# Attention scores as 32-row matmul tiles, operand stacks copied inside SBUF, four elementwise operations moved to GpSimd

## Chip, cores and metric

One core of a Trainium2 chip runs the whole program. The metric is the device time of one execution in microseconds (us); lower is better. Several executions are timed, one of them is also profiled.

## What is computed

A cross-attention block and a gated feed-forward block, each behind a layer norm and with a residual add, for 8 sequences ("batches") of 128 tokens with 512 features. The attention has 16 heads; each head has 4 channels m, and each channel has a depth of 8, so that 16 x 4 x 8 = 512.

```python
qh, kh, vh = proj(layernorm(x)), proj(ctx), proj(ctx)        # (b, h, s, d=8, m=4)
qh, kh, vh = (t + 0.1 * amp * einsum('bhsdi,hij->bhsdj', t, interference) for t in (qh, kh, vh))
scores  = einsum('bhqdm,bhkdm->bhqkm', qh, kh) / sqrt(8)     # one 128 x 128 matrix per head and m
weights = softmax(scores, axis=3)                            # over the keys k
out     = einsum('bhqkm,bhkdm->bhqdm', weights, vh)
x = x + out @ Wo.T + bo
x = x + (silu(ln(x) @ Wg.T) * (ln(x) @ Wu.T)) @ Wd.T         # width 1376
```

## The kernel before

Everything is float32. To use TensorE's faster fp32r format without losing precision, each operand of a large product is split in a high part (a rounded copy, made by ScalarE) and a low part (the rest, made by VectorE), and three products are added: high x high, high x low, low x high. A projection of one batch is thus 12 matmuls of 128 x 512.

**Stage one, attention (to about 365 us).** The program is one loop over steps g that every engine walks in the same order, its own instructions only. `plan()` says at which step each job stands. A job is a small chain over engines, for instance `("proj", KW, b)` (key projection of batch b on TensorE, bias added by VectorE into `kq`) or `("stack", KW, b)`. In the loop one step is one head; 16 steps are one batch. A step has, on TensorE:

- pass A (line 804): the scores of the head, queries on the partitions, 128 x 512 (4 channels m side by side). VectorE reduces them to a negated maximum over the keys (line 642).
- pass B (lines 892 and 894), 12 steps later (`LAG_B`): the scores again, transposed, plus, by a second matmul, the negated maximum. ScalarE takes the exponential into `PT` (line 550).
- the weighted sum over the keys (line 911), `LAG_V` = 14 steps behind: 4 matmuls of 32 output rows each, one for each m, that run in four 32-column tiles of the array. Three heads make one "region" of PSUM that ScalarE copies out (line 559).

Because the four channels of a head are separate 8-deep products, the moving operand is made **block-diagonal**: `Kst`/`Qst` hold a batch's operand with 96 rows (4 channels x 3 parts x 8), and GpSimd multiplies it with a mask (line 421), four times for each four heads, into `Kbd`/`Qbd`, so that one 96-row matmul with 512 columns gives all four channels.

The **stack** job puts `kq`, transposed and split, into that 96-row form. As rows have to change partitions, SyncE's DMA queue writes three pieces of 256 KB to DRAM (`stack_scratch`, line 332), waits for them, and reads 768 KB back as 96 rows of 8 KB (line 344). The first score matmul of batch b waits for these loads.

The jobs of batch b+1 that prepare operands (`OPERANDS`: norm, split_ctx, proj_k, xT, stack_k, proj_q, stack_q, proj_v) and those of batch b-1 that finish its result (`RESULTS`: norm_out, oT, out, norm2, x2T) stand between the heads of batch b. "shift" transposes the maxima for pass B. In TensorE's queue everything is in program order, and so it is in SyncE's DMA queue.

**Stage two, feed-forward (from about 365 us).** 22 blocks of 36 matmuls of 128 x 512; this stage is not touched by the change.

Of the kernel before, what the change touches and what calls it, by code (L numbers as in the profile page):

```python
# [44 lines left out]
RESULTS = dict(shift_0=9, shift_1=18, 
               norm_out_0=27, norm_out_1=31, oT=33, out=34, norm2=35, x2T=38)

PREPARE = dict(weights_v=-4, proj_v=-3, bias_v=-4, split_wo=-4, biasT=-4, bias_out=-1, batch_1=2)

WEIGHTS = dict(load=115, split=(120, 124, 129))  # L50

BLOCKS = dict(gate=(16, 20), up=(17, 22), split=25)


def plan():
# [17 lines left out]
    for b in range(B):  # L73
        t = H * (b - 1)
        late = PREPARE["batch_1"] if b == 1 else 0
        if b:
            place(t + OPERANDS["norm"], "norm", b)
            place(t + late + OPERANDS["split_ctx"], "split_ctx", b)
            place(t + late + OPERANDS["proj_k"], "proj", KW, b)
            place(t + late + OPERANDS["xT"], "xT", b)  # L80
            place(t + late + OPERANDS["stack_k"], "stack", KW, b)
            place(t + late + OPERANDS["proj_q"], "proj", QW, b)
            place(t + late + OPERANDS["stack_q"], "stack", QW, b)
# [1 line left out]
        t += H
        place(t + RESULTS["shift_0"], "shift", b, 0)
        place(t + RESULTS["shift_1"], "shift", b, 1)
# [891 lines left out]
```

## Time and profile before

| | us |
|---|---|
| median of 3 runs (538.07 to 539.70) | 539.28 |
| span of the profiled execution | 540.6 |
| first score matmul of batch 0 | 46.9 |
| first score matmul of batch 1 | 75.9 |
| time from one batch to the next after that | 37.9 |
| last job of the attention stage (x2T of batch 7) ends | 365.6 |

TensorE is busy for 94% of the span. Busy times of an engine count its instructions alone; a matmul's row gives the time to its modelled end, so that pipelined matmuls overlap and the distance between two starts is what one costs. "PEclk" is the share of TensorE's full clock that was granted.

### The profile page before, as it was taken

The numbers are of one execution on the slowest core, as the hardware profiler recorded it, in microseconds if no ns is written. First come the engines' busy times: TensorE is split into PE (matmuls) and PEld (weight loads), VectorE is DVE, ScalarE is ACT, GpSimd is POOL, SyncE is SP. The second block draws the span as 40 slices with busy tenths as digits, with TensorE's granted clock in tenths as the row PEclk, the third lists the DMA queues.
The fourth block names the chain that finished last, engine by engine and source line by source line (L and its number), as shares of the span: only waits on it lengthen the run. The fifth ranks groups of instructions, "written<-read, shape, count | busy, mean of one in ns | idle before, by whom it ended". The sixth has DMA issues, their size and how long they took to land.

```text
span 540.6 us, 7992 instructions
## 1 busy us (share of the span) xinstructions
PE 509.9 (94%) x2940; PEld 348.8 (65%) x2940; DVE 278.8 (52%) x495; ACT 189.1 (35%) x405; POOL 194.3 (36%) x287
## 2 busy tenths in 40 slices
PE   4787779999999999999999999999999999999997
PEld 4774446465565565565664645478888878888885
DVE  3664824665656575666656487344454424222223
ACT  2341324534444445334345366513333311111110
POOL 3017553754846657656746585200000000000000
PEclk9898989999999999999999999999999999999999
DMA  7363633614706617426327057407525004000002
GB/s 232 138 186 87 173 101 86 175 52 136 196 21 176 157 41 202 109 78 184 91 85 209 20 161 267 118 21 255 160 72 149 32 1 149 8 0 1 1 1 78
DMA packets 65830, 59.58 MB, mean 110 GB/s; under 512 B 4896, under 2 KB 54048, under 8 KB 64256
## 3 DMA queue, kind: packets, MB, share of 16 engines
q1 hardware_dynamic: 65792, 59.07, 38.1%
q8 instruction: 24, 0.39, 0.3%
q14 instruction: 14, 0.11, 0.1%
HBM read 38.09 MB, written 20.97 MB: 109 GB/s over the span
## 4 chain that ended last, share of the span: by engine, by line
PE 83%; issue 5%; DMA 5%; DVE 3%; ACT 2%; SPq 1%; POOL 1%; POOLq 0%; ACTq 0%
PE PS L774 37%; PE PS L925 11%; PE PS L894 9%; PE PS L804 8%; PE PS L911 7%; PE PS L892 5%; DMA Qst<-stack_scratch 2%; DMA stack_scratch<-kqL 2%; PE PS L866 1%; PE PS L857 1%; PE PS L822 1%; DMA bcol<-in_bv_dram 1%; ACT reg L559 1%; DVE WL L602 1%; PE PS L874 1%
## 5 line engine op out<-in xcount | busy, mean ns | idle before, releaser
L421 POOL TENSOR_SCALAR Qbd<-Qst,mask 96x512 fp32r<-96x512 f32 x128 | 92.4, 736 | 67.5 <-PE PS L894 67.5
L642 DVE TENSOR_REDUCE mx<-PS 128x4 f32<-128x512 f32 x128 | 87.0, 688 | 41.4 <-PE PS L804 39.0
L550 ACT ACTIVATE PT<-PS 128x512 f32<-128x512 f32 x128 | 76.3, 596 | 76.8 <-PE PS L894 75.0
L421 POOL TENSOR_SCALAR Kbd<-Kst,mask 96x512 fp32r<-96x512 f32 x128 | 89.0, 710 | 30.9 <-DMA Kst<-stack_scratch 25.3
L804 PE MATMUL PS<-Kbd,Qst 96*128 96x512 f32 x128 | 63.5, 500 | 8.7 <-DMA Qst<-stack_scratch 6.1
L894 PE MATMUL PS<-nmbd,sel 64*128 64x512 f32 x128 | 63.6, 497 | 0.0
L892 PE MATMUL PS<-Qbd,Kst 96*128 96x512 f32 x128 | 55.8, 436 | 0.0
L911 PE MATMUL PS<-PT,Vpad 128*32 128x128 f32 x1024 | 54.5, 286 | 0.2 <-ACT PT L550 0.2
L894 PEld LDWEIGHTS PS<-nmbd,sel 64*128 64x128 f32 x128 | 23.5, 184 | 39.4 <-issue 39.4
L626 DVE SCALAR_TENSOR_TENSOR hu<-th,PS 128x512 f32<-128x512 f32 (+1 forms) x22 | 15.1, 686 | 62.4 <-ACT th L471 62.4
L804 PEld LDWEIGHTS PS<-Kbd,Qst 96*128 96x128 f32 x128 | 23.9, 188 | 34.7 <-issue 16.0
L911 PEld LDWEIGHTS PS<-PT,Vpad 128*32 128x32 f32 x1024 | 20.3, 108 | 31.1 <-issue 29.2
L471 ACT ACTIVATE th<-PS 128x512 f32<-128x512 f32 (+1 forms) x22 | 13.1, 597 | 68.5 <-PE PS L774 66.0
L458 ACT ACTIVATE hH<-hf 128x512 fp32r<-128x512 f32 (+1 forms) x22 | 13.9, 632 | 63.0 <-DVE hf L631 63.0
L774 PE MATMUL PS<-x2H,uH 128*128 128x512 f32 (+1 forms) x88 | 34.4, 391 | 0.0
L774 PE MATMUL PS<-x2H,gH 128*128 128x512 f32 (+1 forms) x88 | 34.4, 391 | 0.0
L774 PE MATMUL PS<-x2H,gL 128*128 128x512 f32 (+1 forms) x88 | 34.3, 390 | 0.0
L774 PE MATMUL PS<-x2L,uH 128*128 128x512 f32 (+1 forms) x88 | 34.3, 390 | 0.0
L774 PE MATMUL PS<-x2H,uL 128*128 128x512 f32 (+1 forms) x88 | 34.3, 390 | 0.0
L774 PE MATMUL PS<-x2L,gH 128*128 128x512 f32 (+1 forms) x88 | 34.3, 389 | 0.0
L925 PE MATMUL PS<-dH,hH 128*128 128x512 f32 (+1 forms) x88 | 34.3, 389 | 0.0
L925 PE MATMUL PS<-dL,hH 128*128 128x512 f32 (+1 forms) x88 | 34.3, 389 | 0.0
(111 smaller groups left out, 841.4 us busy)
## 6 DMA issues: line engine op xcount, KB each, us to landing
stack_scratch<-kqH SPq DMA_DIRECT2D x32, 256.0 KB, 2.8
Kst<-stack_scratch SPq DMA_DIRECT2D x8, 768.0 KB, 5.3
Qst<-stack_scratch SPq DMA_DIRECT2D x8, 768.0 KB, 5.8
stack_scratch<-kqL SPq DMA_DIRECT2D x16, 256.0 KB, 3.0
fin<-in_WgT_dram SPq DMA_DIRECT2D x10, 256.0 KB, 3.3
fin<-in_WuT_dram SPq DMA_DIRECT2D x10, 256.0 KB, 3.8
fin<-in_WdT_dram SPq DMA_DIRECT2D x10, 256.0 KB, 4.0
xin<-in_x_dram SPq DMA_DIRECT2D x8, 256.0 KB, 2.9
```

Source lines behind the costliest of these rows:

```text
L421: pool.tensor_scalar(bd[q % 2][:, :, m, :], st[b % ring][:, GH * u:GH * u + GH, :].bitcast(F32), mask96[:, m:m + 1], 1.0, ALU.mult, ALU.mu ...
L458: act.activation(hH[n % 2][0:mj, :], hf[0:mj, :], ACT.Copy).then_inc(hH_ready, 1)
L471: act.activation(th[0:mj, :], PS[0:mj, n % 2, :], ACT.Tanh, scale=0.5).then_inc(th_ready, 1)
L550: act.activation(PT[e % PTN][:, :, :], PS[:, 2 + e % 2, :].rearrange("p (m t) -> p m t", m=M), ACT.Exp, scale=DK ** -0.5).then_inc(exp_rea ...
L626: dve.scalar_tensor_tensor(out=hu[0:mj, :], in0=th[0:mj, :], scalar=1.0, in1=PS[0:mj, n % 2, :], op0=ALU.add, op1=ALU.mult).then_inc(hu_re ...
L642: dve.tensor_reduce(mx[:, :, h], PS[:, g % 2, :].rearrange("p (m t) -> p m t", m=M), AX.X, ALU.max, negate=True).then_inc(max_ready, 1)
L774: last = pe.matmul(out_, lhs(l, i), rhs(r, i), start=(k == 0), stop=(k == 3 * n - 1))
L804: pe.matmul(PS[:, g % 2, :], Qst[b % 2][:, h, :], Kbd[g // GH % 2][:, h % GH].rearrange("p m t -> p (m t)"), start=True, stop=True).then_i ...
L892: pe.matmul(PS[:, 2 + e % 2, :], Kst[b % KST][:, h, :], Qbd[e // GH % 2][:, h % GH].rearrange("p m t -> p (m t)"), start=True, stop=False)
L894: pe.matmul(PS[:, 2 + e % 2, :], sel[:, h % HALF, :], nmbd[e // HALF % 2][:, :, :].rearrange("p m t -> p (m t)"), start=False, stop=True). ...
L911: last = pe.matmul(PS[32 * m:32 * m + 32, 4 + rg % 2, 0:S], Vpad[b % 2][:, h, m, :], PT[v % PTN][:, m, :], start=(i == 0), stop=(h == regi ...
L925: last = pe.matmul(PS[:, 4 + t, :], a[n % 2][0:mj, t * S:t * S + S], c[j][0:mj, :], start=(j == 0 and k == 0), stop=(j == FB - 1 and k == 2))
```

## The change

Four parts that belong together:

1. **Scores as 32-row tiles.** A step is now a *pair* of heads (8 steps a batch, `PAIRS`). `Kst` and `Qst` have 128 rows: channel m at rows 32m to 32m+31, of which 24 hold the three parts. Each head and channel is a matmul of its own with 24 rows (pass A) or 26 rows (pass B) and 128 columns, at row tile 32m of the array. A pair has 16 of them. Channels 0 and 1 write one PSUM bank, channels 2 and 3 another, so each pass is made in two halves, and the second half waits for the first (`a_half`, `b_half`). Pass A no longer alternates between two banks: it needs both, so that pass A of a pair waits for both maxima of the pair before.
2. **No block-diagonal operands.** The masks and GpSimd's 256 multiplications go. The negated maximum is two more rows (24 and 25) of the query stack against rows of ones in the key stack, set once by memsets on GpSimd. "shift" is now made four times a batch, and its result is copied into these rows by two small DMAs.
3. **Stacks SBUF to SBUF.** A stack job is 12 DMAs of 64 KB on SyncE's queue, each from 128 partitions (512 B of each) to 8 partitions (8 KB into each), and no round trip through DRAM. Key and query stacks have three buffers each.
4. **Four operations from VectorE to GpSimd**, once a batch: the low part of the context (`cL`), the normalized `xin`, `xres + bob`, and the second norm's `on`.

The weighted sum is made for three heads at a time (`regions`), and the steps of all jobs are laid out anew for 8 steps a batch.

```diff
+SLOT = 32
+RROWS = PARTS * DK
+SROWS = RROWS + 2
+LAGP = 5
+RING = 3
+PTN = 4
-OPERANDS = dict(norm=-3, split_ctx=-1, proj_k=1, xT=1, stack_k=3, proj_q=5, stack_q=8, proj_v=15)
+OPERANDS = dict(norm=-2, split_ctx=-1, proj_k=2, xT=2, stack_k=3, proj_q=4, stack_q=5, proj_v=6)
...
# SyncE, job "stack"
-                        own = scr[w, b % 2]
+                        r = b % RING
+                        st = (Kst, Qst)[w][r]
...
                         for part, src in enumerate(((kqH, kqL, kqH), (kqH, kqH, kqL))[w]):
-                            sp.dma_start(own[:, part].rearrange("m d h t -> (d h) m t"),
-                                         src[w][:, :, :].bitcast(F32)).then_inc(stack_written[w], 16)
-                        sp.wait_ge(stack_written[w], 16 * PARTS * (b + 1))
...
-                        sp.dma_start((Kst, Qst)[w][b % ring][:, :, :].rearrange("p h t -> p (h t)").bitcast(F32),
-                                     own.rearrange("m s d h t -> (m s d) (h t)")).then_inc(stack_in[w][b % ring], 16)
+                            for m in range(M):
+                                r0 = SLOT * m + DK * part
+                                sp.dma_start(st[r0:r0 + DK, :, :].bitcast(F32),
+                                             src[w][:, m, :].bitcast(F32)).then_inc(stack_in[w][r], 16)
+                    if j[0] == "shift":
...
+                        for p in range(2):
+                            sp.dma_start(Qst[j[1] % RING][RROWS + p:P:SLOT, 4 * u:4 * u + 4, :].bitcast(F32),
+                                         nmT[q % 2][4 * M * p:4 * M * (p + 1), :].bitcast(F32)).then_inc(nm_in[q % 2], 16)
...
# GpSimd
-                for m in range(M):
-                    pool.tensor_scalar(bd[q % 2][:, :, m, :], st[b % ring][:, GH * u:GH * u + GH, :].bitcast(F32),
-                                       mask96[:, m:m + 1], 1.0, ALU.mult, ALU.mult).then_inc(bd_built[w], 1)
...
+                    if j[0] == "split_ctx":
+                        pool.wait_ge(act_done, ACTED[j])
+                        pool.tensor_tensor(cL[:, :, :], cin[:, :, :], cH[:, :, :].bitcast(F32), ALU.subtract
+                                           ).then_inc(low_ctx, 1)
...
# VectorE, each pair
+                    for k in range(2):
+                        dve.tensor_reduce(mx[:, 2 * k:2 * k + 2, 2 * i:2 * i + 2],
+                                          PS[:, k, :].rearrange("p (m h t) -> p m h t", m=2, h=2),
+                                          AX.X, ALU.max, negate=True).then_inc(max_ready, 1)
...
# TensorE, each pair: scores(g); pass B has the same form with K, Q exchanged, SROWS rows and banks 2 and 3
+                    since(pe, max_ready, 2 * g)
...
+                for half in range(2):
+                    if first:
+                        Q, K = Qst[b % RING], Kst[b % RING]
+                        if half:
+                            pe.wait_ge(a_half, g + 1)
+                        for h in range(2):
+                            for bank in range(2):
+                                r0 = SLOT * (2 * bank + half)
+                                last = pe.matmul(PS[:, bank, (2 * half + h) * S:(2 * half + h + 1) * S],
+                                                 Q[r0:r0 + RROWS, 2 * i + h, :], K[r0:r0 + RROWS, 2 * i + h, :],
+                                                 start=True, stop=True, tile_position=(r0, 0))
+                        last.then_inc((a_half, a_ready)[half], 1)
```

The order of instructions, first on SyncE's DMA queue, in the middle of the run, from a batch's key stack to its query stack, before (`stack_scratch` is in DRAM; `kqH` and `kqL` are the high and low parts):

```order
L332 DMA stack_scratch<-kqH 128x4x128 [waits dve_done]
L332 DMA stack_scratch<-kqL 128x4x128
L332 DMA stack_scratch<-kqH 128x4x128
L344 DMA Kst<-stack_scratch 96x2048 [waits kbd_built,b_ready,stack_written0]
L357 DMA x_scratch<-oTH 512x1x128 [waits dve_done]
L357 DMA x_scratch<-oTL 512x1x128
L332 DMA stack_scratch<-kqH 128x4x128 [waits dve_done]
L332 DMA stack_scratch<-kqH 128x4x128
L332 DMA stack_scratch<-kqL 128x4x128
L344 DMA Qst<-stack_scratch 96x2048 [waits qbd_built,a_ready,stack_written1]
L323 DMA cin<-in_ctxT_dram 128x4x128 [waits low_ctx]
```

The same place of the same queue now (`nmT` holds the transposed maxima of four heads):

```order
L333 DMA xin<-in_x_dram 128x512 [waits job_ready]
L347 DMA Kst<-kqH 8x16x128 [waits b_ready,dve_done]
L347 DMA Kst<-kqH 8x16x128 x3
L347 DMA Kst<-kqL 8x16x128 x4
L347 DMA Kst<-kqH 8x16x128 x4
L354 DMA Qst<-nmT 4x4x128 [waits act_done]
L354 DMA Qst<-nmT 4x4x128
L347 DMA Qst<-kqH 8x16x128 [waits b_ready,dve_done]
L347 DMA Qst<-kqH 8x16x128 x7
L347 DMA Qst<-kqL 8x16x128 x4
L354 DMA Qst<-nmT 4x4x128 [waits act_done]
```

Eight DMAs have become 24, none of which waits for another, and small copies of maxima stand between and behind the two stacks.

On TensorE, in the middle of the run, two heads of the loop before, around the transposes of x2T (`on`):

```order
L804 MATMUL PS<-Kbd,Qst 128x512 [waits max_ready]
L874 MATMUL PS<-ident,on 128x128 [waits x2n_ready,dve_done]
L874 MATMUL PS<-ident,on 128x128 x3
L892 MATMUL PS<-Qbd,Kst 128x512 [waits exp_ready]
L894 MATMUL PS<-nmbd,sel 128x512
L911 MATMUL PS<-PT,Vpad 32x128 [waits exp_ready]
L911 MATMUL PS<-PT,Vpad 32x128 x3
L804 MATMUL PS<-Kbd,Qst 128x512 [waits max_ready]
```

TensorE now, one pair (step 3 of a batch) from its scores to the transposes of the key stack (`kq`):

```order
L800 MATMUL PS<-Kst,Qst 128x128 [waits exp_ready,nm_in1,max_ready]
L800 MATMUL PS<-Kst,Qst 128x128 x3
L811 MATMUL PS<-Qst,Kst 128x128 x4
L800 MATMUL PS<-Kst,Qst 128x128 [waits a_half]
L800 MATMUL PS<-Kst,Qst 128x128 x3
L811 MATMUL PS<-Qst,Kst 128x128 [waits b_half]
L811 MATMUL PS<-Qst,Kst 128x128 x3
L830 MATMUL PS<-PT,Vpad 32x128 [waits exp_ready,reg_ready]
L830 MATMUL PS<-PT,Vpad 32x128 x3
L885 MATMUL PS<-ident,kq 128x128 [waits dve_done]
L885 MATMUL PS<-ident,kq 128x128 x3
```

Six wide matmuls of two heads have become sixteen narrow ones, all scores stand ahead of a step's jobs, and they wait for the maxima (`max_ready`), the exponentials (`exp_ready`) and the copied maxima (`nm_in`) together.

## Rows read from the trace of the kernel before

**Rows 1.** The page, its first line.
```profile
span 540.6 us, 7992 instructions
```
**Rows 2.** The chain that ended last, start us, length us, what; "out" of two batches.
```profile
190.97 0.44 PE PS L870 x4
191.41 2.79 PE PS L774 x12
...
229.38 2.78 PE PS L774 x12
```
**Rows 3.** Busy time of each engine over one batch of the loop.
```profile
191.41:229.38 37.97, 37.65 (x254) 22.48 (x253) 23.86 (x45) 16.68 (x39) 23.29 (x35) 1.00 0.46 125
```
**Rows 4.** The timeline of TensorE: start us, length us; one head, then the next.
```profile
201.81 0.50 PE L804 MATMUL PS<-Kbd,Qst 96*128 96x512 f32 x1
202.14 0.40 PE L892 MATMUL PS<-Qbd,Kst 96*128 96x512 f32 x1
202.47 0.49 PE L894 MATMUL PS<-nmbd,sel 64*128 64x512 f32 x1
202.89 0.43 PE L911 MATMUL PS<-PT,Vpad 128*32 128x128 f32 x8
203.25 0.50 PE L804 MATMUL PS<-Kbd,Qst 96*128 96x512 f32 x1
```
**Rows 5.** Groups by line: count, busy us, mean ns, idle before.
```profile
L421 POOL TENSOR_SCALAR Qbd<-Qst,mask 96x512 fp32r<-96x512 f32 x128 | 92.4, 736 | 67.5 <-PE PS L894 67.5
L642 DVE TENSOR_REDUCE mx<-PS 128x4 f32<-128x512 f32 x128 | 87.0, 688 | 41.4 <-PE PS L804 39.0
L747 DVE TENSOR_TENSOR nm<-mx,nm 128x32 fp32r<-128x32 f32 x16 | 8.1, 508 | 0.5
```
**Rows 6.** Groups by line: the longest and shortest of the four moved operations.
```profile
L683 DVE TENSOR_SCALAR xin<-xin,mv,rstd 128x512 f32<-128x512 f32 x8 | 6.9, 863 | 0.0
L730 DVE TENSOR_SCALAR on<-xres,mv,rstd 128x512 f32<-128x512 f32 x8 | 5.1, 641 | 1.7 <-POOL rstd L430 1.3
```
**Rows 7.** The timeline of SyncE's DMA queue: start and length of an issue.
```profile
27.67 0.37 SPq L332 DMA_DIRECT2D stack_scratch<-kqH  x1
...
35.15 0.92 SPq L332 DMA_DIRECT2D stack_scratch<-kqH  x2
36.11 0.64 SPq L332 DMA_DIRECT2D stack_scratch<-kqL  x1
```
**Rows 8.** Line 332, the writes of a stack to DRAM: issue to landing.
```profile
DMA to landing us min/median/max: 2.3/2.8/5.4
```
**Rows 9.** Line 344, the loads of a stack from DRAM: issue to landing.
```profile
DMA to landing us min/median/max: 5.0/5.5/7.1
```
**Rows 10.** Half microseconds of stack writes (204.0) and of a load (208.5 and on); GB/s last.
```profile
208.50:209.00 0.50, 0.50 (x6) 0.22 (x6) 0.16 (x1) 0.50 (x1) 0.00 (x0) 1.00 1.08 393
...
209.50:210.00 0.50, 0.50 (x3) 0.14 (x3) 0.37 (x2) 0.17 (x1) 0.00 (x0) 1.00 1.00 246
...
204.00:204.50 0.50, 0.50 (x3) 0.39 (x3) 0.47 (x1) 0.00 (x0) 0.50 (x1) 1.00 1.05 305
```
**Rows 11.** Busy times around batch 1's first scores; PEclk, DMA share, GB/s last.
```profile
70.00:76.00 6.00, 2.15 (x16) 1.16 (x15) 0.00 (x0) 0.72 (x3) 4.41 (x8) 1.00 0.72 176
76.00:80.00 4.00, 4.00 (x16) 2.17 (x17) 2.64 (x6) 1.71 (x3) 1.21 (x2) 0.52 0.00 0
80.00:84.00 4.00, 4.00 (x15) 3.16 (x13) 0.43 (x2) 0.00 (x0) 0.00 (x0) 0.62 0.00 0
```
**Rows 12.** The timeline: first score matmul of batch 1.
```profile
75.88 0.56 PE L804 MATMUL PS<-Kbd,Qst 96*128 96x512 f32 x1 [3.85 <-DMA Qst<-stack_scratch]
```
**Rows 13.** The timeline of TensorE: first score matmul of batch 7.
```profile
302.81 0.50 PE L804 MATMUL PS<-Kbd,Qst 96*128 96x512 f32 x1
```
**Rows 14.** The chain: x2T of batch 7 and what follows.
```profile
364.96 0.63 PE PS L874 x4
365.59 2.73 PE PS L774 x12
```

More of the change, by code:

```diff
@@ L38, in region_last, with regions @@
     return min(PER * r + PER, H) - 1
-OPERANDS = dict(norm=-3, split_ctx=-1, proj_k=1, xT=1, stack_k=3, proj_q=5, stack_q=8, proj_v=15)
[L45 to L52, printed above, removed]
+OPERANDS = dict(norm=-2, split_ctx=-1, proj_k=2, xT=2, stack_k=3, proj_q=4, stack_q=5, proj_v=6)
+RESULTS = dict(shift=(2, 4, 6, 8), norm_out_0=12, norm_out_1=14, oT=15, out=16, norm2=16, x2T=17)
+PREPARE = dict(weights_v=-4, proj_v=-3, bias_v=-4, split_wo=-4, biasT=-4, bias_out=-1)
+WEIGHTS = dict(load=57, split=(58, 60, 62))
+BLOCKS = dict(x2=-3, load=1, gate=(2, 3), up=(5, 7), split=10)
+def regions(g):
+    out = []
+    for r in range(REG):
+        b, over = divmod(g - LAGP - 1 - region_last(r) // 2, PAIRS)
+        if over == 0 and 0 <= b < B:
+            out.append((b, r))
+    return out
 def plan():
@@ L73, in plan @@
     for b in range(B):
[L74 to L75 removed]
+        t = PAIRS * b
+        for u in range(GROUPS):
+            place(t + RESULTS["shift"][u], "shift", b, u)
+    for b in range(B):
+        t = PAIRS * (b - 1)
         if b:
             place(t + OPERANDS["norm"], "norm", b)
[L78 to L83, printed above, removed]
+            place(t + OPERANDS["split_ctx"], "split_ctx", b)
+            place(t + OPERANDS["proj_k"], "proj", KW, b)
+            place(t + OPERANDS["xT"], "xT", b)
+            place(t + OPERANDS["stack_k"], "stack", KW, b)
+            place(t + OPERANDS["proj_q"], "proj", QW, b)
+            place(t + OPERANDS["stack_q"], "stack", QW, b)
             place(t + OPERANDS["proj_v"], "proj", VW, b)
[L85 to L87 removed]
+        t += PAIRS
         place(t + RESULTS["norm_out_0"], "norm_out", b, 0)
@@ new lines, in _ @@
+            for g in steps:
+                scores(g)
+                for b, r in regions(g):
+                    rg = REG * b + r
+                    if r == 0:
+                        ended(pe, "proj", VW, b)
+                    if rg < 2:
+                        ended(pe, *order[max(n for n in range(first_jobs) if BANK[n] == 4 + rg)])
+                    since(pe, reg_ready, rg - 1)
+                    for h in range(PER * r, region_last(r) + 1):
+                        v = PAIRS * b + h // 2
+                        pe.wait_ge(exp_ready, 2 * v + 2)
+                        for m in range(M):
+                            last = pe.matmul(PS[32 * m:32 * m + 32, 4 + rg % 2, 0:S], Vpad[b % 2][:, h, m, :],
+                                             PT[v % PTN][:, m // 2, 2 * (m % 2) + h % 2, :],
+                                             start=(h % PER == 0), stop=(h == region_last(r)),
+                                             tile_position=(0, 32 * m))
+                        last.then_inc(v_ready, 1)
```

301 lines of the change are left out of this document (125 added, 176 removed).

## The prediction, as it was put on record

> **What bounds the kernel now.** I read the chain that ended last first. Between the "out" jobs of two batches it takes 229.38 - 191.41 = 37.97 us, and all of it is TensorE [rows 2]. The busy times of that stretch say the same: TensorE 37.65 of 37.97 us, VectorE 23.86, GpSimd 23.29, ScalarE 16.68 [rows 3]. So in the steady part each microsecond that TensorE loses or gains counts, until another engine is the longest. The timeline of one head shows where its time goes: starts at 201.81, 202.14, 202.47, 202.89, 203.25, so pass A 0.33, pass B 0.33 + 0.42, weighted sum 0.36, together 1.44 [rows 4]. A 128 x 512 product of a projection takes 2.78 / 12 = 0.23 [rows 2]; the 0.1 to 0.2 more in a head is a weight load that nothing covers, and a pause when the shape of the tile changes (same rows: the second matmul of pass B has 64 rows, not 96). The batch is then 16 x 1.44 = 23.0 for the heads, 4 x 2.78 = 11.1 for projections and "out", the rest transposes (0.44 for four [rows 2]).
>
> What doesn't show in this chain are the operand stacks: each goes to DRAM and back while TensorE does other heads. Only ahead of batch 1 the timeline shows the wait, 3.85 us, for `Qst` [rows 12].
>
> **What the change does to TensorE.** A pair of heads has scores of 2 x (0.33 + 0.33 + 0.42) = 2.16 us now. After it there are 16 matmuls of 128 columns. No row has this shape. From below: the weighted sum has 8 pieces of 128 columns in four tiles that start and end together, in 0.36 [rows 4], so 16 in 0.72. From above: four 128 x 128 transposes take 0.44, one after another [rows 2], so 16 take 1.76. I take 0.9, near the former, since the tiles are apart in the array in both, plus a wait for each half. That saves 1.26 a pair, 8 x 1.26 = 10 a batch, and grouping the weighted sum by three heads saves the change of tile twice in three. TensorE's work of a batch would be some 37.7 - 10 - 0.6 = 27.
>
> **What comes late instead.** Pass A of a pair needs both maxima of the last pair. A maximum takes 0.69 [rows 5], two 1.38, and pass A about 0.95 until its last result is seen, so a step has at least 2.4 us however little TensorE has to do. VectorE's 23.9 loses four operations of 0.64 to 0.86 [rows 6], 2.9 in all, and gains two more pairs of nm operations (0.5 each at most [rows 5]). GpSimd, with 256 multiplications of 0.7 [rows 5] gone, has room: I let the four take 1 us each there, hidden. If that cover were gone, `on` would delay x2T by about 0.5 us. x2T now comes one step after "out", and its chain (add 0.69, moments 1.05, GpSimd, `on`) makes that step 3.8 us long.
>
> So I walk a steady batch. From its first scores: step 0, scores 0.9, three heads' sum 0.9, "out" 2.8: 4.6. Step 1: 3.8. Step 2: scores 0.9, sum 0.9, projection 2.8, transposes 0.4: 5.1. Step 3, until VectorE has made `kqL` of the next key stack behind its maxima: 4.1. Together 17.6. Then the stack can be sent. Steps 4 to 7 take 12 more, and the query stack is ready to be sent 7 us after the key stack. If landing cost nothing the batch would take 17.6 + 12 = 29.6.
>
> **The stacks** are the term that decides. After step 3 come 12 DMAs, then 12 more, and the next batch's first scores wait for all 24. Each moves 64 KB, from 128 partitions into 8. With D for one DMA behind another, they take 24 D + 2.3 (the shortest landing of a write [rows 8]). Nothing of the next batch's key stack can start before, as its projection stands behind those scores in TensorE's queue. So a batch takes 17.6 + 2.3 + 24 D = 19.9 + 24 D when 2.3 + 24 D is more than the 12 us of steps 4 to 7.
>
> What is D? From below: an issue on SyncE takes 0.37 to 0.64, two 0.92 [rows 7], so about 0.48. The DMA engines moved rows of 512 B at 305 GB/s [rows 10], which for 64 KB would be 0.22, less than an issue. From above: the load of 96 rows of 8 KB lands after 5.0 at the least [rows 9], less the 2.3 that a short one needs, 2.7. It puts 8 KB into each partition that it writes, as each new DMA does; if that is what takes the time, D is 2.7. In its middle the load fell from 393 to 246 GB/s [rows 10], so it was not held by issue. Between ends so far apart I take the geometric middle, sqrt(0.48 x 2.7) = 1.1: a DMA that fills 8 partitions should run slower than one over 128, and each of them must take its 8 KB.
>
> A sentence by itself: the Trainium skill, page "SBUF — State Buffer", section on the DMA port swizzle, says that 16 ports of 27.2 GB/s serve the partitions and that 8 neighbouring ones lie on two of them, so 64 KB would take 1.2 us; by it the total below would be 19 us higher. The load's fall to 246 GB/s doesn't contradict that, and no row shows a transfer into 8 partitions.
>
> **TensorE's clock.** Ahead of batch 1 TensorE was busy 2.15 of 6 us, and then had 0.52 of its clock for 4 us and 0.62 for 4 more [rows 11]. With 2.4 GHz as 1.0 that is the 1.2 GHz level for most of 7 us, and costs 4 x 0.48 + 4 x 0.38 = 3.4 us. With D = 1.1 TensorE idles about 16 us ahead of each batch, so I add 3.4 to each.
>
> **The sum** (D = 1.1).
> - First scores of batch 0: the first stack DMA is issued at 27.7 [rows 7]; 27.7 + 24 x 1.1 + 2.3 = 56.4 (46.9 before). GpSimd's memsets of ones come before 27.7.
> - Batch 0, little work in its steps: 4 steps, 13 until `kqL`, then 26.4 + 2.3: batch 1 starts at 98.1 (75.9 before [rows 12]).
> - Six batches of 19.9 + 26.4 + 3.4 = 49.7: 298.2. Batch 7 starts at 396.3 (302.8 before [rows 13]).
> - From there to the end of x2T of batch 7: 62.8 before (302.8 to 365.6 [rows 13, 14]). After it, no stacks: 8 steps of 2.9, then 10 with "out", two gates, two ups and the last chain, 34: 57, and 3.4 for the clock: 456.7.
> - The feed-forward stays: 540.6 - 365.6 = 175 [rows 1, 14]. Span 631.7.
>
> The profiled span of before, 540.6, is 1.3 above the median of the runs, 539.28. So I predict 630. As a function: span = 420.5 + 192 D, with the clock's 24 in it. It is 540.6 at D = 0.63.
>
> **Rivals.**
> - *The stacks are bound by issue* (D 0.5). Then the query stack, sent 7 us after the key stack, lands 6 + 2.3 after that: a batch is 17.6 + 7 + 8.3 = 32.9 with a wait of 3.3, too short for the clock. Start 43.3, batch 1 at 71.6, batch 7 at 269, end 269 + 57 + 175 = 501, as median 500. For it: the issue row and 305 GB/s; against it: those writes went to DRAM. It would be faster by 7%. Chance 0.28.
> - *In between*: D from 0.5 to 0.63, or D 0.5 and narrow matmuls that run one after another (1.76 for a pair: 8 x 0.86 = 7 more a batch, half of it under VectorE's maxima, 23 to 45 in all). 505 to 538. Chance 0.08, and 0.04 for within 0.3%.
> - *The whole load per partition* (D 2.7): 420.5 + 518 = 939. Its rows are of 96 partitions at once; chance 0.02 of anything above D 1.4 (690).
> - *SyncE's queue holds up the maxima*: a shift's two copies stand behind 12 stack DMAs, land 14 us late at D 1.1, and pass B of pair 2 waits for them. In this forecast that lies under the wait for the query stack and costs nothing; it decides only where D is 0.6 to 0.8, with 1 to 3 us a batch, 7 to 20 in all.
>
> **How the numbers follow.** Forecast (D 0.9 to 1.3): 0.50, its own range 590 to 665. D 0.63 to 0.9, still slower, 545 to 590: 0.08. Above: 0.02. Issue bound 0.28, in between 0.08, same 0.04. Faster by over 0.3% (what a measurement of this kernel tells from no change): 0.36, same 0.04, slower 0.60. Of the issue-bound case a third is left out below 495 and little above 665: the range is 495 to 665.
>
> **What the profile after would show.** (1) The stack DMAs: landing of the last of 12 about 14 us behind the first issue; 8 us would mean the issue-bound rival. (2) TensorE's first scores of a batch wait for the DMA into `Qst`, 16 us or so; distance from batch to batch near 50. (3) Scores of a pair in 0.9 us; 1.7 would mean that the tiles don't overlap. (4) Light steps no shorter than 2.4 us. (5) PEclk under 1 after each wait. (6) The feed-forward again 175 us. I am wrong if D is 0.6 or less: the sum then turns over, and nothing else in it is large enough to turn it back.

## The result, and the profile after

The changed kernel takes 697.38 us (median of 4 runs, 691.01 to 701.41) against 539.49 for the kernel before in the same call: 1.287 times as long, interval 1.279 to 1.295. The forecast was slower, 630 us, with 665 as the upper end. The direction and the place were right, the size was not: 63.1 us are missing between the sum's 631.7 and the profiled span, 694.8. Ratios here and below leave out executions more than 1.5% above the fastest of the same kernel; medians take in all. Line 347 of the changed kernel issues a stack copy, 354 a shift copy; 800 and 811 are the scores of pass A and pass B, 755 the products, 902 the transposes of x2T, 453 and 437 `on` and `xin` on GpSimd, 447 and 433 `xres` and `cL`. In the kernels of the experiments the numbers of the lines shift a little; names of tiles stay.

The page of the changed kernel (against [rows 1]):

```profile
span 694.8 us, 9155 instructions
PE 502.5 (72%) x3596; PEld 385.1 (55%) x3596; DVE 253.2 (36%) x491; ACT 176.6 (25%) x373; POOL 72.2 (10%) x66
PEclk9985656956966876786875685555878999999999
PE 48%; SPq 14%; issue 13%; DMA 12%; POOL 5%; DVE 5%; ACT 2%; POOLq 0%; ACTq 0%; DVEq 0%
```

TensorE was busy for 94% of the span; now it is 72%. The issuing of DMAs (SPq) and DMAs stand in the chain (7 of the 12% are the load of the residual, which is queued behind the 24 copies and so lands when they have), and PEclk is 5 to 8 in most slices of the first stage.

The eight steps of batch 3, from its first scores to those of batch 4: start and end, length, busy times of TensorE, its weight loads, VectorE, ScalarE and GpSimd; PEclk, DMA share and GB/s last (against [rows 3] and [rows 11]):

```profile
208.50:215.60 7.10, 7.04 (x53) 5.23 (x53) 1.29 (x2) 2.15 (x5) 2.54 (x2) 0.60 0.03 9
215.60:221.20 5.60, 1.59 (x23) 1.09 (x22) 3.38 (x8) 1.09 (x2) 3.39 (x3) 0.98 0.13 48
221.20:229.20 8.00, 7.95 (x58) 6.03 (x57) 2.30 (x4) 2.23 (x5) 1.29 (x1) 0.58 0.25 70
229.20:231.90 2.70, 2.35 (x47) 1.69 (x46) 2.29 (x5) 2.13 (x5) 0.00 (x0) 1.00 0.35 97
231.90:238.80 6.90, 6.30 (x37) 4.51 (x37) 3.14 (x7) 1.54 (x4) 0.00 (x0) 0.75 0.40 46
238.80:241.30 2.50, 2.45 (x57) 1.87 (x56) 2.19 (x5) 1.43 (x4) 0.00 (x0) 1.00 0.67 52
241.30:251.20 9.90, 4.65 (x32) 3.12 (x31) 3.74 (x11) 2.54 (x7) 0.56 (x1) 1.00 0.65 56
251.20:263.00 11.80, 3.71 (x48) 2.65 (x48) 2.33 (x5) 1.96 (x4) 0.00 (x0) 0.52 0.75 95
```

This batch is 54.5 us long, 37.97 before; the others lie between 45.9 and 58.7. There are three stretches in which TensorE is mostly idle (busy for 1.59 of 5.60, 4.65 of 9.90, 3.71 of 11.80), and in the step behind each its clock, with 2.4 GHz as 1.0, is near the 1.2 GHz level (0.58, 0.52, and 0.60 in the first step of a batch).

What those waits end on: the timeline of TensorE (the last bracket is the idle time and its releaser), two sums over the whole run (us, times, longest), and SyncE's queue, start and length of the issues:

```profile
196.41 0.32 PE L800 MATMUL PS<-Kst,Qst 24*128 24x128 f32 x2 [4.30 <-issue]
208.51 0.47 PE L800 MATMUL PS<-Kst,Qst 24*128 24x128 f32 x2 [8.50 <-issue]
220.58 0.68 PE L902 MATMUL PS<-ident,on 128*128 128x128 f32 x4 [3.96 <-POOL on L453]
```

```profile
PE PS L800 <- issue: 86.4, 13, 10.6
PE PS L800 <- DMA Qst<-kqL: 24.7, 2, 15.1
```

```profile
178.42 2.65 SPq L347 DMA_DIRECT2D Kst<-kqH  x4
181.11 2.58 SPq L347 DMA_DIRECT2D Kst<-kqL  x4
183.74 2.58 SPq L347 DMA_DIRECT2D Kst<-kqH  x4
186.36 1.16 SPq L354 DMA_DIRECT2D Qst<-nmT  x2
188.18 6.38 SPq L347 DMA_DIRECT2D Qst<-kqH  x8
194.60 4.68 SPq L347 DMA_DIRECT2D Qst<-kqL  x4
...
200.60 0.38 SPq L360 DMA_DIRECT2D xres<-in_x_dram  x1
```

From 178.42 to 208.51, 30.1 us, 24 copies pass: (30.1 - 2.3) / 24 = 1.16 us for one, where [rows 7] had bounded the issue at 0.48. The issue itself takes 0.65 (2.58 / 4); the last ones are longer, 4.68 for four. In most batches the profile names no releaser of the first scores ("issue"); in two it names the copy into `Qst`, and so it does in e2 below. The pair of shift copies issued at 186.36 behind 12 stack copies holds TensorE until 196.41, as the last rival said. There too the bracket says "issue"; in the kernel of e13, where these waits are partly filled, the releasers of the scores are both copies, into `Qst` from `kqL` and from `nmT` (13.9 us in all):

```profile
L803 PE MATMUL PS<-Kst,Qst 24*128 24x128 f32 x512 | 61.0, 318 | 55.6 <-DVE mx L640 16.1 <-DMA Qst<-kqL 16.1 <-DMA Qst<-nmT 13.9
```

The moved operations by groups (count, busy, mean ns; against [rows 6]):

```profile
L453 POOL TENSOR_SCALAR on<-xres,mv,rstd 128x512 f32<-128x512 f32 x8 | 16.6, 2077 | 0.8
L437 POOL TENSOR_SCALAR xin<-xin,mv,rstd 128x512 f32<-128x512 f32 x8 | 16.6, 2074 | 0.0
L447 POOL TENSOR_TENSOR xres<-xres,bob 128x512 f32<-128x512 f32 x8 | 10.2, 1272 | 175.5 <-DMA xres<-in_x_dram 175.5
```

Set beside the sum: batch 0 starts at 58.8 us (56.4), batch 1 at 104.7 (98.1), six batches take 54.2 each (49.7), batch 7 from its first scores until its x2T is transposed and split 90 (60.4), the feed-forward 175 (175). That is 2.4 + 4.2 + 27 + 29.6 us.

### The profile page after: what moved, and what is told of

It reads as the page before. It is cut to its first block, busy times and chain, and to the rows that moved or that the text cites. A ratio compares the mean times of both kernels' runs of the same rounds, so it can differ in the third digit from the quotient of the medians.

```text
span 694.8 us, 9155 instructions
## 1 busy us (share of the span) xinstructions
PE 502.5 (72%) x3596; PEld 385.1 (55%) x3596; DVE 253.2 (36%) x491; ACT 176.6 (25%) x373; POOL 72.2 (10%) x66
## 4 chain that ended last, share of the span: by engine, by line
PE 48%; SPq 14%; issue 13%; DMA 12%; POOL 5%; DVE 5%; ACT 2%; POOLq 0%; ACTq 0%; DVEq 0%
PE PS L755 26%; SPq L347 12%; PE PS L918 9%; DMA xres<-in_x_dram 7%; PE PS L800 5%; DMA Qst<-kqL 3%; PE PS L830 3%; POOL on L453 2%; PE PS L850 2%; DVE mx L640 2%; SPq L354 1%; POOL xres L447 1%; PE PS L902 1%; POOL cL L433 1%; ACT PT L496 1%
## 5 line engine op out<-in xcount | busy, mean ns | idle before, releaser
L800 PE MATMUL PS<-Kst,Qst 24*128 24x128 f32 x512 | 70.3, 360 | 131.0 <-issue 86.4
L800 PEld LDWEIGHTS PS<-Kst,Qst 24*128 24x128 f32 x512 | 50.0, 238 | 161.1 <-issue 128.4
L496 ACT ACTIVATE PT<-PS 128x512 f32<-128x512 f32 x128 | 69.3, 594 | 150.5 <-PE PS L811 150.4
L811 PE MATMUL PS<-Qst,Kst 26*128 26x128 f32 x512 | 69.4, 357 | 0.3
L811 PEld LDWEIGHTS PS<-Qst,Kst 26*128 26x128 f32 x512 | 48.8, 234 | 2.8 <-issue 1.7
L830 PEld LDWEIGHTS PS<-PT,Vpad 128*32 128x32 f32 x1024 | 35.9, 143 | 6.1 <-ACT PT L496 0.3
L755 PE MATMUL PS<-WH,cH 128*128 128x512 f32 x64 | 32.5, 508 | 5.9 <-POOL cL L433 3.5
L918 PE MATMUL PS<-dH,hL 128*128 128x512 f32 (+1 forms) x88 | 35.0, 397 | 0.0
L690 DVE TENSOR_TENSOR kq<-PS,bias 128x512 f32<-128x512 f32 x16 | 11.1, 692 | 62.8 <-PE PS L755 62.8
L902 PE MATMUL PS<-ident,on 128*128 128x128 f32 x32 | 7.8, 391 | 32.7 <-POOL on L453 32.7
```

The source lines that it names most:

```text
L496: act.activation(PT[e % PTN][:, k, :, :], PS[:, 2 + k, :].rearrange("p (c t) -> p c t", c=4), ACT.Exp, scale=DK ** -0.5).then_inc(exp_read ...
L755: last = pe.matmul(out_, lhs(l, i), rhs(r, i), start=(k == 0), stop=(k == 3 * n - 1))
L800: last = pe.matmul(PS[:, bank, (2 * half + h) * S:(2 * half + h + 1) * S], Q[r0:r0 + RROWS, 2 * i + h, :], K[r0:r0 + RROWS, 2 * i + h, :], ...
L811: last = pe.matmul(PS[:, 2 + bank, (2 * (1 - half) + h) * S:(2 * (1 - half) + h + 1) * S], K[r0:r0 + SROWS, 2 * k + h, :], Q[r0:r0 + SROWS ...
L830: last = pe.matmul(PS[32 * m:32 * m + 32, 4 + rg % 2, 0:S], Vpad[b % 2][:, h, m, :], PT[v % PTN][:, m // 2, 2 * (m % 2) + h % 2, :], start ...
L902: last = pe.transpose(ps[:, k * S:k * S + S], on[:, k * P:k * P + P], ident[:, :])
```

## The experiments

All are the changed kernel with one thing altered, unless said. Medians; ratios to the kernel before, timed beside it, with the 95% interval. In the edits shown, type casts, semaphore increments and the waits that follow from them are left out.

**Half the bytes (e1).**

```
-  sp.dma_start(st[r0:r0 + DK, :, :], src[w][:, m, :])
+  sp.dma_start(st[r0:r0 + DK, 0:H // 2, :], src[w][0:P // 2, m, :])
```

> Each of the 192 stack copies moves heads 0 to 7 only, 32 KB instead of 64 KB (half of each operand is left out, so the scores of heads 8 to 15 are not those of the reference); number, order, rows and waits of the copies are the same. Theory A, the bytes that go into 8 partitions set the time of a copy (1.16 us each in the changed kernel): D falls to the issue time, 0.62 to 0.7, and the stretch from the first key copy to the next batch's first scores from 30.1 to 18 to 20 us; total 590 to 620. Theory B, a fixed time for each copy (its queueing, its semaphore) sets it: D stays 1.1 to 1.2 and the stretch 28 to 30, total 685 to 700.

602.46 us (one run). The stretch is 19.5 to 19.9 us in the steady batches, and the last four issues of a batch take 2.58 and not 4.68. Theory A. As each copy also reads from 64 partitions only, this run alone does not say which end of a copy took the time.

**Rows 4 partitions apart (e2).**

```
-  r0 = SLOT * m + DK * part
-  sp.dma_start(st[r0:r0 + DK, :, :], src[w][:, m, :])
+  r0 = SLOT * m + part
+  sp.dma_start(st[r0:SLOT * m + SLOT:4, :, :], src[w][:, m, :])
```

> Same copies and same 64 KB each, but row d of an operand goes to partition 32m + 4d + part instead of 32m + 8 part + d, so that the 8 rows written by one copy lie 4 partitions apart (tiles of 31 and 32 rows with zeros in Q where nothing is stacked; the low part of the negated maxima, which cancels in the softmax, is not copied, so a shift has one copy and not two). Theory A, neighbouring partitions share a way in: D falls to the issue time, 0.62 to 0.7, the stretch of 30.1 us to 17 to 19, total 580 to 615. Theory B, 8 KB into each partition takes its time wherever the partition lies, or a copy over 8 partitions is worked on by few DMA engines: D stays 1.1 to 1.2, total 685 to 700.

One copy for a shift, not two, and tiles of 31 and 32 rows come with it. 599.77 us, ratio 1.113 (1.107 to 1.119), and a stretch of 19.2 to 19.9 us in the steady batches, a little above the 17 to 19 expected. SyncE's queue, and TensorE's wait behind it:

```profile
139.64 2.66 SPq L347 DMA_DIRECT2D Kst<-kqH  x4
142.35 2.58 SPq L347 DMA_DIRECT2D Kst<-kqL  x4
144.97 2.58 SPq L347 DMA_DIRECT2D Kst<-kqH  x4
...
155.29 2.58 SPq L347 DMA_DIRECT2D Qst<-kqL  x4
```

```profile
159.53 0.48 PE L801 MATMUL PS<-Kst,Qst 31*128 31x128 f32 x2 [3.89 <-DMA Qst<-kqL]
```

The last four issues take 2.58 and not 4.68, and the last copy lands 1.66 us after its issue ends (159.53 - 157.87): bytes, number and source of the stack copies are the same, only the partitions written differ. (The second shift copy that is missing is one issue of under 0.6 us in the stretch.) So which partitions a copy writes, and not the 8 KB for each, is what made a copy take 1.16 us where 0.65 would do. Nor did few of the 16 DMA engines do the work: in step 7 of the changed kernel, shown above, their mean busy share was 0.75, at only 95 GB/s. The Trainium skill, "SBUF — State Buffer", Door 1, puts 8 neighbouring rows on 2 ports and 8 rows that lie 4 apart within a slot of 32 on 8 ports; by its 27.2 GB/s for a port a copy would take 1.2 us in the one case and 0.3 in the other, an estimate. The trace agrees: 1.16 us, and no more than the 0.65 of an issue. From here on the issue is the bound, and the kernel is still 60 us slower than before.

**The four operations on VectorE again (e3).**

```
-  pool.tensor_scalar(on[:, :], xres[:, :], mv2[:, 0:1], rstd2[:, 0:1], ...)
+  dve.tensor_scalar(on[:, :], xres[:, :], mv2[:, 0:1], rstd2[:, 0:1], ...)
...
```

> The changed kernel with the four SBUF-only operations of a batch (xin, cL, xres, on) on VectorE again. On GpSimd they took 2.07, 1.27, 1.27 and 2.08 us against 0.86, 0.73, 0.68 and 0.64 on VectorE before. Theory A, they lie on the path of steps 1 and 2 (TensorE waits for `on` 4 us and for `xin` behind it): 2 to 3.5 us a batch and some more in the last two batches, 20 to 35 in all, total 662 to 677. Theory B, my prediction's: they are hidden, `on` costs 0.5 us a batch, and the wait for the stacks takes up what is won: total 690 to 697.

683.10 us, ratio 1.265 (1.257 to 1.272): 14 us less, between the ranges of the two theories. In the batch looked at, steps 1 and 2 fell from 5.6 and 8.0 to 4.5 and 6.6 us, which over the batches would be more than 14. In this profile the stretch from the first key copy to the next scores is longer, 31.7 us in the mean of eight batches against 30.8; whether that comes of the edit is not shown.

**TensorE kept busy in two waits (e4).**

```
+  for _ in range({0: 32, PAIRS - 1: 16}.get(i, 0)):
+      pe.matmul(PS[:, 0, :], WH[3][:, 0, 0:P], WH[3][:, 1, :], start=True, stop=True)
   ...  pe.wait_ge(stack_in[w][b % RING], ...)
```

> The changed kernel with matmuls of 128 x 512 whose results nobody reads, put where TensorE waits for DMAs: 16 ahead of the scores of step 7 of a batch, 32 ahead of the first scores of the next. Nothing else is changed. Theory A, the low clock after these waits is a cost of its own, 3.4 us a wait or more as predicted: granted clock near 1.0 in steps 0 to 3, the 24 us of these steps fall by 3 to 6, total 650 to 675. Theory B, steps 0 to 3 are bound by other engines and the clock costs little: clock 1.0 but 690 to 697. If the added matmuls themselves overrun the waits, the total is above 697.

685.06 us, ratio 1.269 (1.259 to 1.279): 12 us less, more than theory B gives and less than A's 650 to 675. Where the matmuls reached to the end of the wait (batch 4, batch 7) step 0 took 4.6 to 4.7 us at a clock of 1.00; where they ended early (batch 3) 6.2 at 0.72.

**Three DMAs for a stack (e5).** On the 31- and 32-row tiles of e2; the projections' columns are ordered so that a transpose gives partitions (m, d, 4 heads):

```
-  for m in range(M):
-      sp.dma_start(st[r0:r0 + DK, :, :], src[w][:, m, :])
+  sp.dma_start(st[part:P:4, :, :], src[w][:, :, :])
```

> The changed kernel with the columns of the key and query projection in another order, so that the 128 partitions of kqH and kqL are (m, d, 4 heads) and one DMA of 256 KB fills 32 partitions, 4 apart, with 2 KB pieces: 3 DMAs for a stack instead of 12, 6 for a batch instead of 24. TensorE's work is the same. If the stacks were all that holds the changed kernel, the stretch from the first key copy to the next batch's first scores falls from 30.1 us (19.3 with strided rows) to the 12 to 15 us of steps 4 to 7, and without a long wait the clock stays near 1.0: period 33 to 38, total 520 to 560. Rival: the steps themselves are longer than my sum had them (24 us for steps 0 to 3 and not 17.6), so that even with stacks that cost nothing the period stays near the 38.0 of the kernel before: total 555 to 585, no gain over before.

559.30 us, ratio 1.034 (1.027 to 1.040). 559 lies in the ranges of both: the stacks are hidden, yet the period is 36 to 38 us, as before the change. Step 0 takes 4.7 us, steps 1 and 2 still 5.5 to 6.0 and 7.3 to 8.1, which points to `on` and the clock.

**The stacks by way of DRAM (e6).**

```
-  sp.dma_start(st[r0:r0 + DK, :, :], src[w][:, m, :])
+  sp.dma_start(own[:, part].rearrange("m d h t -> (d h) m t"), src[w][:, :, :])
+  ...
+  sp.dma_start(st[SLOT * m:SLOT * m + RROWS, :, :], own[m])
```

> The changed kernel with its stacks by way of DRAM, as the kernel before had them: three writes of 256 KB, a wait for them, and a read of 24 rows of 8 KB for each of the four tiles. Row tiles, GpSimd's four operations and the order of jobs stay. From the rows of the kernel before (a write 2.8, a read 5.5) a stack takes about 1.5 + 3 + 6 = 10 us, so the stretch would be 9.8 + 10 = 20 us against 30.1: total 595 to 625. If instead the reads into 24 partitions share their way in as the copies do (192 KB into 24 neighbouring partitions), a stack takes 15 and the total is 640 to 660.

625.28 us, ratio 1.155 (1.148 to 1.161), just above the upper end of the first theory. From the first key write at 150.66 to the next scores at 172.61 it takes 21.95 us, against 30.1. So SBUF to SBUF in this form costs 72 us more than the way by DRAM.

**A weights load moved (e7)**, the third to step 60, on the kernel of e5.

```
-  place(WEIGHTS["load"], "ffw_load", j)
+  place(WEIGHTS["load"] + (0, 0, 3)[j], "ffw_load", j)
```

> The kernel of the run before last (3 DMAs for a stack) with one job moved: the third load of feed-forward weights is issued at step 60 and no longer at 57, so that the queue of SyncE does not stand at a wait for the first weights' low parts with the shift copies of batch 7 behind it. Theory A: that wait is the 9.4 us of step 59 in the changed kernel and costs 5 to 6 us. Theory B: the time goes elsewhere (TensorE's own work at step 59), under 1 us.

559.28 us, ratio 1.036 (1.030 to 1.042): nothing. Theory A fell, and of B the cause: step 59 stays at 10.4 us, but not for TensorE's own work. TensorE waits 7.49 us of it for VectorE's maxima, and the timelines of ScalarE and VectorE there say why:

```profile
313.04 0.63 ACT L482 ACTIVATE gH<-fin 128x512 fp32r<-128x512 f32 x1 [6.24 <-DMA fin<-in_WdT_dram]
```

```profile
313.70 0.69 DVE L619 TENSOR_TENSOR gL<-fin,gH 128x512 fp32r<-128x512 f32 x1 [7.71 <-ACT gH L482]
...
315.51 1.28 DVE L653 TENSOR_REDUCE mx<-PS 128x4 f32<-128x512 f32 x2
```

The split of step 58 is queued ahead of the maxima and waits for weights whose load SyncE issues at 306.00, behind the writes of x2T of batch 5.

**The same with the four operations on VectorE (e8).** The edit of e3.

> As the last one, with the four SBUF-only operations on VectorE again. Theory A, with the stacks out of the way steps 1 and 2 are on the path and shrink by the 1.4 us of `on` and the 1.2 us of `xin`: 2.5 us or more a batch, 18 to 30 us less than the last one (with all stacks in place the move gave 14). Theory B, VectorE, now with less idle time, delays the maxima by as much as it saves: within 5 us of it.

529.74 us, ratio 0.979 (0.975 to 0.984): 30 us less than with GpSimd, theory A at its upper end. With the stacks hidden the same edit is worth twice as much. In step 1 TensorE now waits 2.36 us for `on`. Two of its steps, busy times and clock:

```profile
209.90:214.30 4.40, 1.55 (x21) 1.06 (x20) 3.47 (x7) 1.49 (x3) 0.55 (x1) 1.00 0.15 60
214.30:221.00 6.70, 6.61 (x57) 4.98 (x57) 3.00 (x7) 1.82 (x5) 0.00 (x0) 0.75 0.30 82
```

**Weights at step 55**, the third load at 60, in the changed kernel (e9) and in that of e8 (e10).

```
-WEIGHTS = dict(load=57, ...
+WEIGHTS = dict(load=55, ...
```

> The changed kernel with two jobs moved: the first two loads of feed-forward weights at step 55 and not 57, the third at 60. In the trace of the changed kernel step 59 takes 9.4 us: VectorE's maxima stand behind the low parts of the first weights (step 58), and those behind the load, issued at step 57 behind the writes of x2T of batch 6. (In the run with the third load alone moved that step stayed at 9.8 to 10.5.) Theory A, the load is late: step 59 falls to 3.5 to 5 us, total 5 to 7 us less, 690 to 693. Theory B, the queue is late for another reason (the stack copies ahead of it): step 59 stays above 8 and the total within 2 us of 697.

696.25 us, ratio 1.287 (1.279 to 1.294). Step 59 fell from 10.1 to 4.1 us, as theory A said: the next step's first scores, in the changed kernel and here, where step 59 starts at 455.76:

```profile
456.45 0.47 PE L800 MATMUL PS<-Kst,Qst 24*128 24x128 f32 x2 [7.13 <-DVE mx L640]
459.83 0.47 PE L800 MATMUL PS<-Kst,Qst 24*128 24x128 f32 x2 [1.14 <-DVE mx L640]
```

But the total, expected at 690 to 693, did not follow: batch 7 started 9 us later in this profiled execution than in that of the changed kernel (439.0, 429.8), and the runs spread over 10 us. The step is shown, its worth is not.

> The kernel of e8 (3 DMAs for a stack, the four operations on VectorE) with the weights loaded at step 55. By theory A of the last run step 59, 9.9 us there, falls to 3 to 4: total 522 to 525 instead of 529.7. Rival: 1.5 MB of weights ahead of the residual and operand loads delays these, 528 to 532.

526.60 us, ratio 0.969 (0.961 to 0.977). Step 59 went from 10.0 to 4.1; 3 us less in the median, between the two ranges and at the edge of what the runs resolve. In the profiled execution (528.43) batches 1 and 2 took 4.6 us more than in that of e8, which ate most of the gain.

**x2T one step later**, in the kernels of e8 (e11) and e10 (e12).

```
-RESULTS = dict(..., out=16, norm2=16, x2T=17)
+RESULTS = dict(..., out=16, norm2=16, x2T=18)
```

> The kernel of e8 with x2T one step later (two steps behind out, as the kernel before had it four heads behind), nothing else. In e8 TensorE is busy 1.56 of 4.4 us of step 1 to 2 (it waits for `on`), and its clock is 0.75 in the step behind it. Theory A, that chain is 2.4 us of wait and about 1.2 of clock: period 34.3 to 31 to 32, total 505 to 515. Theory B, the transposes lengthen a step that VectorE bounds, and the gain is under 1 us a batch: 522 to 528.

534.41 us, ratio 0.980 (0.975 to 0.985), that of e8: no gain, and neither range met. VectorE in step 1, in the longest of the executions (541.41):

```profile
222.39 0.69 DVE L739 TENSOR_TENSOR xres<-PS,xres 128x512 f32<-128x512 f32 x1 [1.26 <-PE PS L771]
...
224.88 0.55 DVE L732 TENSOR_SCALAR on<-xres,mv,rstd 128x512 f32<-128x512 f32 x1 [0.66 <-POOL rstd L431]
225.34 1.28 DVE L635 TENSOR_REDUCE mx<-PS 128x4 f32<-128x512 f32 x2
```

The maxima stand behind the add, the moments and `on`; TensorE waits for them 3.47 us, longer than before, since it has no transposes to do there.

> Both: weights at step 55 and x2T one step later. If the two are apart the gains add: 498 to 510, 6 to 8% under the kernel before. If the load collides with the last batches: 510 to 518.

538.56 us, ratio 0.987 (0.978 to 0.996), no better than the load alone (0.969) and outside both ranges; there was no gain of x2T to add. One of its four runs took 1042.67 us, with every product of TensorE about twice as long, for which nothing here shows the cause; the others took 530.20, 537.52 and 539.60.

**Matmuls in all three waits (e13)**, in the changed kernel: 40 ahead of the first scores, 16 ahead of step 7, 16 ahead of x2T, which fill most of each wait.

> The changed kernel with matmuls of 128 x 512 whose results nobody reads in all three waits of a batch: 40 ahead of the first scores, 16 ahead of step 7, 16 ahead of the transposes of x2T (the run with 32 and 16 in two of them gave 685). Theory A, the low clock costs 5 us a batch or more: steps 0 to 3, 24.3 us now, fall to 19 to 20 in every batch, granted clock 0.95 or more, total 650 to 665. Theory B, it costs the 3.4 us a batch of the sum or less, and what the run before gave is all: 675 to 690.

666.86 us, ratio 1.230 (1.220 to 1.240): 30 us less than the changed kernel, just above theory A's 650 to 665. Steps 0 to 3 of batch 4:

```profile
255.30:260.00 4.70, 4.65 (x58) 3.47 (x57) 1.29 (x2) 1.90 (x5) 2.56 (x2) 1.00 0.03 9
260.00:265.40 5.40, 5.32 (x37) 3.98 (x36) 3.39 (x8) 1.09 (x2) 3.24 (x3) 1.00 0.13 50
265.40:270.60 5.20, 5.16 (x58) 3.96 (x57) 2.21 (x4) 1.98 (x5) 1.45 (x1) 1.00 0.37 106
270.60:273.30 2.70, 2.35 (x49) 1.70 (x48) 2.29 (x5) 2.14 (x5) 0.00 (x0) 1.00 0.39 103
```

18.0 us at a clock of 1.00, where the changed kernel has 7.1 + 5.6 + 8.0 + 2.7 = 23.4: 5.4 us of these four steps were the clock.

**Such matmuls in the x2T wait (e14)**, 10 of them, in the kernel of e10.

> The kernel of e10 with 10 such matmuls ahead of x2T's transposes, where TensorE waits 2.4 us for `on`. Theory A, the low clock of step 2 (0.75 there, 6.7 us) is what this wait costs beyond itself: step 2 falls to 5.3 to 5.6 us, period 34.2 to 33, total 516 to 520 against 526.6. Theory B, it is bound by VectorE: no change, 525 to 528.

516.38 us, ratio 0.957 (0.951 to 0.964), theory A: 10 us less than e10 by the medians, 6 by the ratios. The two steps shown for e8, here:

```profile
205.40:209.90 4.50, 3.91 (x34) 2.90 (x34) 3.51 (x8) 1.60 (x3) 0.55 (x1) 1.00 0.15 58
209.90:215.10 5.20, 5.15 (x61) 3.98 (x61) 3.03 (x7) 1.47 (x5) 0.00 (x0) 1.00 0.38 106
```

The wait is as long as before, 4.5 us for the step; the one behind it is 5.2 at 1.00 and not 6.7 at 0.75.

**`on` behind the maxima (e15)**, in the kernel of e12.

```
-out=16, norm2=16, x2T=18)
+out=16, norm2=17, x2T=18)
```

> The kernel with the weights at step 55 and x2T at 18 (538.6 in the last call), with norm2, VectorE's `on`, at step 17 too, behind the maxima of that step. In the trace with x2T moved alone, step 1 stayed at 4.5 us: VectorE's maxima stand behind the add, the moments and `on`, which waits for GpSimd's rstd, TensorE is idle for 3.47 us, and the next 8.5 us run at a clock of 0.61. Theory A, VectorE's order is the cause: step 1 falls to 3.1 us, step 2 to 6.0 to 6.5, period to 32 to 33, total 508 to 518. Theory B, the clock falls after any such wait and takes it back: 525 to 535.

519.66 us, ratio 0.962 (0.957 to 0.969), against 0.987 with norm2 at 16: some 13 us less, and between the two ranges, nearer to A. Step 1 takes 3.2 us, as expected, so VectorE's order was the cause of its length; step 2 takes 7.3 at a clock of 0.77, more than the 6.0 to 6.5 expected.

**The 24 copies, strided, the four operations on VectorE (e16).** The edits of e2, e3 and e9.

> The 24 copies of 64 KB with rows 4 partitions apart (599.8 us with the four operations on GpSimd), with these on VectorE and the weights at step 55. It is the world of my issue-bound rival, with issues of 0.66 us instead of 0.5. By the walk: 18.4 us to kqL as in e8, 9.8 until the query stack can be sent (its issues stand behind 7.9 us of key copies), 7.9 and 1.7: period 36 to 39, total 550 to 570. If clock and steps cost what they did with GpSimd's operations in place: 585 to 600.

572.23 us, ratio 1.060 (1.055 to 1.065): period 41 us, a little above my walk's 36 to 39 (which took 18.4 us to kqL from e8's steps; the first key copy goes out there at 19.6, 224.78 after 205.2). With its stacks bound by issue the kernel is still 6% slower than before.

**Matmuls in the wait of step 1 (e17)**, 9 of them, in the kernel of e15.

> The kernel of e15 with 9 matmuls of 128 x 512 whose results nobody reads at the end of step 1, in its wait of 2.3 us for the maxima. Theory A, the clock is what is left: step 1 3.3 and step 2 5.2 to 5.5 us, period 33.5 to 31.5, total 505 to 510, 6% under the kernel before. Theory B, with x2T and xT in step 2 TensorE has 6.5 us to do there at any clock: 514 to 520.

511.23 us, ratio 0.951 (0.947 to 0.955), the fastest version, 28 us under the kernel before. Steps 1 and 2:

```profile
205.40:208.60 3.20, 3.15 (x26) 2.23 (x25) 2.93 (x7) 1.09 (x2) 0.55 (x1) 1.00 0.21 82
208.60:214.50 5.90, 5.82 (x62) 4.42 (x61) 3.54 (x8) 1.98 (x5) 0.00 (x0) 1.00 0.15 43
```

Step 2 is 5.9 at full clock and not 5.2 to 5.5, as x2T's transposes are in it: the total lies between my two theories, nearer to A.

## Why the prediction was wrong, by its own steps

The measured time is above the stated 665, where the prediction had put 2% of its chance. Piece by piece, in us, the sum against the profiled execution:

| piece | sum | measured | more |
|---|---|---|---|
| start to the first key copy | 27.7 | 26.6 | -1.1 |
| 8 stretches, first key copy to next first scores | 229.6 | 246.8 | 17.2 |
| batch 0, first scores to first key copy | 13.0 | 16.4 | 3.4 |
| batch 1, the same | 21.0 | 16.8 | -4.2 |
| batches 2 to 6, the same | 105.0 | 123.2 | 18.2 |
| batch 7 until its x2T is split | 60.4 | 90.0 | 29.6 |
| feed-forward | 175 | 175 | 0 |

- *The stacks are the term that decides*: right, and a little too small. The eight stretches took 28.2 to 33.2 us each and not 28.7, so D was 1.19 in the mean and not 1.1: 17 us. That the middle between 0.48 and 2.7 came within a tenth of it was in part luck: neither bound, the issue and 8 KB for each partition, is what holds a copy, which by e2 is the choice of the partitions written. Hiding the stacks (e5) takes away 138 us.
- *TensorE's work in a step*: right where it can be seen alone. Scores of a pair took 0.92 us (0.9), light steps 2.5 to 2.7 (2.4 at least), from a batch's first scores to the first key copy it took 19.1 us at full clock (255.28 to 274.36 in e13; 17.6 in the walk, the difference being step 1, 5.4 and not 3.8, with `on` on GpSimd). That batch 1 came out shorter than its 21.0 is a slip of the sum: "out" and x2T come two batches behind, so that batch 1 has neither. The feed-forward's 175 is in part luck: before, 2.7 us of an "up" stood behind x2T, now this product is made ahead of it, and from the first product of line 918 (925 before) to the end it is 174.7 us (520.09 to 694.8) against 172.3 (368.3 to 540.6), as the first ones run at half the clock (0.50 from 520.1 to 523.0).
- *TensorE's clock*: the term was 3.4 us a batch, for one wait. This step failed. [rows 11] gave the price of one wait, and there are three in a batch: the clock also falls behind the 4 us for `on`, so that two steps of 7 to 8 us run near 0.6. From the first scores to the first key copy the changed kernel takes 24.5 us (208.51 to 232.97), with the waits filled 19.1: 5.4 and not 3.4. With the 1.5 us of the walk above that makes 3.5 a batch, 17.5 of the 18.2 in batches 2 to 6. Filling the waits takes 30.5 us off the whole kernel; the sum had 24 for the clock.
- *The tail*: this step failed, and it is the largest single miss, 29.6 of 63.1 us. The sum took eight steps of 2.9 for batch 7. Two of them carry "out" and x2T of batch 5, which my own walk priced at 4.6 and 3.8; and step 59 took 10 us, since the feed-forward's weights are loaded one step ahead of their split, with VectorE's maxima queued behind it. The two parts of this stretch of the changed kernel, batch 7's eight steps and the rest until its x2T is split:

```profile
429.80:470.40 40.60, 27.31 (x288) 19.76 (x288) 20.86 (x43) 16.31 (x36) 3.90 (x3) 0.54 0.44 138
470.40:519.80 49.40, 35.73 (x236) 26.47 (x235) 13.29 (x27) 12.32 (x26) 7.83 (x6) 0.74 0.14 44
```

  The sum had 23 and 34 for them, and 3.4 for the clock. Of the 29.6, step 59 is 6 by e9's profile. With the load earlier, the stacks hidden, `on` back on VectorE and one wait filled, batch 7 and what follows takes 69.7 (265.1 to 334.8 in e17), still 9 above my 60.4. Most of these 9 lie behind the eight steps; their cause stays open.
- *The four operations on GpSimd take 1 us each, hidden*: wrong. They took 2.08, 2.07, 1.27 and 1.27 us, `on` is on the path (TensorE waits 3.96 us for it), and putting them back gives 14 us, or 30 with the stacks hidden. The nearest row, [rows 5], was an operation with one scalar from SBUF over 96 partitions.
- *A wait for the shift copies*: right in place; 4.30 us in step 7, under the wait for the query stack as said. Of the 16 us or so of idle time ahead of the next scores this leaves 8.5, as steps 4 to 7, that wait among them, took longer than the walk's 12. But that it "costs nothing" held for the wait alone: behind it step 7 ran at 0.52 of the clock.
- *The rival that is bound by issue* had 0.28 and 501 us. It assumed 0.5 us an issue from writes to DRAM [rows 7]; an issue of a stack copy takes 0.65, and with that, the copies spread over partitions, GpSimd off the path and the weights loaded earlier, the kernel takes 572 us. The chance of faster, 0.36, rested mostly on that price.

So the sum was a list of the right causes, in which the copies, the clock, GpSimd and the tail were all priced too low, the tail most of all. They aren't independent: a longer wait also lowers the clock of what follows, so the experiments' gains (12, 14 and 98 us one by one) are not to be added up to a total.

## What to carry to other kernels

Ask of a DMA that fills few partitions which ones they are, and of many small DMAs what one issue costs: here the same 64 KB took 1.16 us into 8 neighbouring partitions and no more than its issue, 0.65, into 8 that lie 4 apart, and three DMAs for twelve, of the same bytes, took another 40 us off. Price a wait of TensorE with what comes behind it: a wait of 2.4 us cost 1.5 us more in the next step. And walk the last batch by itself, with all the jobs that other batches leave in it, each of them against what it waits for.
